# Earlier gate logits, choice and scatters in a linear-attention stage, and eight result buffers with two write queues in the last block

## What was changed

In the linear-attention stage rows are transposed in the even slot rather than the odd one, the gate logits follow for image n-4 rather than n-5, and TensorE's waits on shared PSUM follow suit. The choice of a group is made in one piece, behind the projection's copy, in the slot where it was counted before; count and placement come three slots sooner, the latter behind the row normalisation, and every scatter comes 14 slots behind rather than 17. The slot list is three shorter. In the last block the results have eight buffers, laid over `xf`, which is free by then; GpSimd's queue writes the odd groups and SyncE's the even ones; ScalarE waits for no write; and TensorE does 44 unneeded transposes ahead of the last ones.

```diff
--- before.py
+++ after.py
@@ -901,6 +901,7 @@
     TOGETHER = 4
     GROUPS = TILES // TOGETHER
     SCORE, PROJECT, HEADS, TURN, MISC = 0, 4, 5, 6, 7
+    LATER = 14
 
     with stage(nc, "linear") as (sb, sem):
         full = sb("full", [128, 2, 2, N])
@@ -988,7 +989,7 @@
         def runs(n):
             return 0 <= n < IMAGES
 
-        SLOTS = range(-6, 4 * GROUPS + 17)
+        SLOTS = range(-6, 4 * GROUPS + LATER)
 
         with nc.Block() as block:
             @block.sync
@@ -1054,8 +1055,8 @@
                         root(n - 3, spread, rstd, spread_ready, eps_added, rstd_ready)
                     if odd and runs(n + 2):
                         add_bias(n + 2)
-                    if 0 <= s - 17 < TILES:
-                        scatter(s - 17)
+                    if 0 <= s - LATER < TILES:
+                        scatter(s - LATER)
 
             @block.tensor
             def _(pe):
@@ -1063,8 +1064,7 @@
                     pe.wait_ge(in_normed, n + 1)
                     if n >= 7:
                         pe.wait_ge(rowsT_ready, n - 6)
-                    if n >= 8:
-                        pe.wait_ge(logits_taken, n - 7)
+                        pe.wait_ge(logits_taken, n - 6)
                     if n >= 1:
                         pe.wait_ge(in_ready, n)
                     if n >= 5:
@@ -1091,8 +1091,8 @@
                         pe.wait_ge(vaug_ready, n)
                     if n >= 4:
                         pe.wait_ge(tokens_ready, n - 3)
-                    if n >= 9:
-                        pe.wait_ge(counts_read, (n - 9) // 2 + 1)
+                    if n >= 7:
+                        pe.wait_ge(counts_read, (n - 7) // 2 + 1)
                     for a in range(2):
                         mm = nc.tensor.matmul(ps[:, MISC, a * 128:(a + 1) * 128],
                                               xf[:, n * N + a * 128:n * N + (a + 1) * 128], w["v"][:],
@@ -1145,8 +1145,7 @@
                         pe.wait_ge(normedT_ready, n)
                     if n >= 3:
                         pe.wait_ge(rowsT_ready, n - 2)
-                    if n >= 4:
-                        pe.wait_ge(logits_taken, n - 3)
+                        pe.wait_ge(logits_taken, n - 2)
                     for a in range(2):
                         mm = nc.tensor.transpose(ps[:, TURN, a * 128:(a + 1) * 128], normed[:, a], ident)
                     mm.then_inc(normed_turned, 1)
@@ -1154,8 +1153,8 @@
                 def project_out(n):
                     pe.wait_ge(normedT_ready, n + 1)
                     pe.wait_ge(vaug_ready, min(n + 3, IMAGES))
-                    if n >= 6:
-                        pe.wait_ge(counts_read, (n - 6) // 2 + 1)
+                    if n >= 4:
+                        pe.wait_ge(counts_read, (n - 4) // 2 + 1)
                     if n >= 1:
                         pe.wait_ge(tokens_ready, n)
                     for a in range(2):
@@ -1169,15 +1168,14 @@
                     pe.wait_ge(in_ready, min(n + 7, IMAGES))
                     if n >= 1:
                         pe.wait_ge(rowsT_ready, n)
-                    if n >= 2:
-                        pe.wait_ge(logits_taken, n - 1)
+                        pe.wait_ge(logits_taken, n)
                     for a in range(2):
                         mm = nc.tensor.transpose(ps[:, TURN, a * 128:(a + 1) * 128], rows[:, 2 * n + a, 0:C], ident)
                     mm.then_inc(rows_turned, 1)
 
                 def gate_logits(n):
                     pe.wait_ge(rowsT_ready, n + 1)
-                    pe.wait_ge(normedT_ready, min(n + 4, IMAGES))
+                    pe.wait_ge(normedT_ready, min(n + 3, IMAGES))
                     if n >= 1:
                         pe.wait_ge(logits_taken, n)
                     for a in range(2):
@@ -1191,8 +1189,8 @@
                     pe.wait_ge(chosen_ready, g + 1)
                     if g == 0:
                         pe.wait_ge(counts_cast, 1)
-                    pe.wait_ge(vaug_ready, min(2 * g + 9, IMAGES))
-                    pe.wait_ge(tokens_ready, min(2 * g + 6, IMAGES))
+                    pe.wait_ge(vaug_ready, min(2 * g + 7, IMAGES))
+                    pe.wait_ge(tokens_ready, min(2 * g + 4, IMAGES))
                     own = chosen[:, g % 2]
                     wide = TOGETHER * E3
                     nc.tensor.matmul(ps[:, MISC, 0:wide], before16[:], own.rearrange("p t e -> p (t e)"), start=True,
@@ -1219,17 +1217,17 @@
                             turn_in(n + 2)
                         if runs(n - 2):
                             turn_normed(n - 2)
-                        if s % 4 == 0 and 0 <= s // 4 - 4 < GROUPS:
-                            count(s // 4 - 4)
+                        if runs(n - 4):
+                            turn_rows(n - 4)
                     else:
+                        if s % 4 == 1 and 0 <= s // 4 - 3 < GROUPS:
+                            count(s // 4 - 3)
                         if runs(n - 2):
                             project_out(n - 2)
                         if runs(n + 1):
                             project_v(n + 1)
                         if runs(n - 4):
-                            turn_rows(n - 4)
-                        if runs(n - 5):
-                            gate_logits(n - 5)
+                            gate_logits(n - 4)
                         if runs(n - 1):
                             turn_heads(n - 1)
 
@@ -1294,11 +1292,11 @@
                             take_normed(n - 2)
                         if runs(n + 1):
                             take_keys(n + 1)
+                        if runs(n - 4):
+                            take_rows(n - 4)
                     else:
                         if runs(n - 4):
-                            take_rows(n - 4)
-                        if runs(n - 5):
-                            take_logits(n - 5)
+                            take_logits(n - 4)
 
             @block.vector
             def _(dve):
@@ -1425,11 +1423,7 @@
                 link(nc.vector.tensor_scalar(base[:, 0, :], consts["tile"][:, 0:E3], float(REGION), None, ALU.mult))
                 for s in SLOTS:
                     n, odd = s // 2, s % 2
-                    g = s // 4 - 4
-                    if s % 4 == 1 and 0 <= g < GROUPS:
-                        place_tokens(g)
-                    if s % 4 in (2, 3) and 0 <= g + 1 < GROUPS:
-                        choose(g + 1, s % 4 == 3)
+                    g = s // 4 - 3
                     if not odd:
                         if runs(n - 3):
                             dve.wait_ge(tokens_ready, n - 2)
@@ -1440,9 +1434,14 @@
                             measure_in(n + 3)
                         if runs(n + 1):
                             take_full(n + 1)
+                        if s % 4 == 0 and 0 <= g < GROUPS:
+                            choose(g, False)
+                            choose(g, True)
                     else:
                         if runs(n + 3):
                             normalise_rows(n + 3, spread_in, rstd_in, rstd_in_ready, in_normed)
+                        if s % 4 == 1 and 0 <= g < GROUPS:
+                            place_tokens(g)
                         if runs(n + 1):
                             take_values(n + 1)
                         if runs(n - 2):
@@ -1968,7 +1967,7 @@
 
 
 def expert_outputs(nc, slots, logits, top, outputs, tile_expert, tile_row, weight, experts, b1_rows, arrived, tokens,
-                   gathered, out_dram, consts, ps):
+                   gathered, result, out_dram, consts, ps):
 
 
 
@@ -1991,14 +1990,20 @@
                              "down_done", "y_ready"))
         token_ready, gap_ready, exp_ready, sums_ready = (
             sem(n) for n in ("token_ready", "gap_ready", "exp_ready", "sums_ready"))
-        TURN, UP, DOWN, BIAS, LAST = 0, 2, 4, 7, 6
-        result = sb("result", [128, 4, 512])
+        TURN, UP, DOWN, BIAS, SPARE, LAST = 0, 2, 4, 7, 0, 6
+        WARM = 44
         read_back = [sem(f"read_back{g}") for g in range(8)]
         written = [sem(f"written{g}") for g in range(8)]
         added, last_turned, taken = (sem(n) for n in ("added", "last_turned", "taken"))
 
         def inside(s):
             return s < S3
+
+        def write(queue, g):
+            queue.wait_ge(taken, g + 1)
+            queue.dma_start(out_dram[2 * g:2 * g + 2].rearrange("b c h w -> c b (h w)"),
+                            result[:, 512 * g:512 * g + 512].rearrange("p (b n) -> p b n", b=2))\
+                .then_inc(written[g], 16)
 
         with nc.Block() as block:
             @block.gpsimd
@@ -2012,6 +2017,8 @@
                         out_offset=bass.IndirectOffsetOnAxis(ap=token[:, s % BODY:s % BODY + 1], axis=0),
                         in_=y[:, s % BODY, :], in_offset=None, bounds_check=TOKENS - 1,
                         oob_is_err=False).then_inc(stored[s % BODY], 16)
+                for g in range(1, 8, 2):
+                    write(pool, g)
```

(15 more changed lines are left out.)

## The program it belongs to

```python
    def causal_linear_attn(q, k, v, eps=EPS):
        q = jax.nn.relu(q) + eps
        k = jax.nn.relu(k) + eps
        k_cum = jnp.cumsum(k, axis=2)
        ctx = jnp.cumsum(k[..., :, None] * v[..., None, :], axis=2)
        d_inv = 1.0 / jnp.einsum('bhnd,bhnd->bhn', q, k_cum)
        return jnp.einsum('bhnd,bhnde,bhn->bhne', q, ctx, d_inv)
...
    logits = xt @ Ws + bs
    probs = jax.nn.softmax(logits, axis=-1)
    prob_max = jnp.max(probs, axis=-1)
    routes = jnp.argmax(probs, axis=-1)
...
    out = jnp.einsum('te,etd->td', onehot, y)
    out = out * prob_max[:, None]
...
    t = t + _L3_attn_ref(_ln_t(t), L3_attn_Wq, L3_attn_Wk, L3_attn_Wv, L3_attn_Wo, L3_attn_bo)
    t = t + _L3_ffn_ref(_ln_t(t), L3_ffn_Ws, L3_ffn_bs, L3_ffn_W1, L3_ffn_b1, L3_ffn_W2, L3_ffn_b2)
    x = _from_tokens(t, x)
```

## Baseline

| what | value |
| --- | --- |
| median of 3 runs | 866.24 us (864.35 to 866.54) |
| profiled execution, span | 863.2 us (this one execution; it has no separate time beside its span) |
| TensorE, VectorE, ScalarE, GpSimd busy | 80%, 71%, 48%, 49% of the span |
| 590 to 730 us, attention slots: TensorE, VectorE, ScalarE, GpSimd busy | 115.62, 95.45, 83.17, 87.77 of 140 us |
| 730 to 760 us, drain of that stage: the same | 10.74, 17.03, 3.73, 22.96 of 30 us |
| 851 to 863.2 us, result writes: the same | 8.21, 7.22, 4.78, 0.00 of 12.2 us |

### Its profile

One profiled execution on the slowest core, in us unless ns is written; L12 is line 12 of the kernel. 1 busy time (PEld: TensorE's weight loads), 2 busy tenths in 40 slices (PEclk: granted clock), 3 DMA queues, 4 the chain that ended last, 5 costly groups with the idle time before them and its releaser, 6 DMA issues. The chain is left out here.

```text
span 863.2 us, 21250 instructions
## 1 busy us (share of the span) xinstructions
PE 688.5 (80%) x7173; PEld 521.9 (60%) x7173; DVE 612.1 (71%) x1648; ACT 418.2 (48%) x829; POOL 424.5 (49%) x560
## 2 busy tenths in 40 slices
PE   0658899999999999997746998784988787359994
PEld 0234566666666666665545887762666666349993
DVE  3765578788877777876598888767567776647764
ACT  0355466665655544553264666520766666134442
POOL 0236102222227888879405777702555787724551
PEclk9979999999999999999566999985999999669995
DMA  6740000000000000000001222413400000122216
GB/s 175 225 164 1 2 3 2 3 3 3 2 3 4 3 15 15 21 16 21 25 1 34 53 53 54 47 7 106 119 2 2 14 17 17 53 68 72 65 46 195
DMA packets 42316, 37.39 MB, mean 43 GB/s; under 512 B 8947, under 2 KB 34536, under 8 KB 42212
## 3 DMA queue, kind: packets, MB, share of 16 engines
q1 hardware_dynamic: 35300, 24.55, 10.0%
q0 software_dynamic: 4800, 9.40, 4.8%
q10 hardware_dynamic: 2112, 2.10, 0.8%
HBM read 26.76 MB, written 9.46 MB: 42 GB/s over the span
## 5 line engine op out<-in xcount | busy, mean ns | idle before, releaser
L782 DVE TENSOR_REDUCE attend_negmax<-ps 128x4 f32<-128x1024 f32 (+1 forms) x128 | 139.6, 1090 | 82.9 <-PE ps L586 82.2
L729 ACT ACTIVATE attend_prob<-ps 128x1024 f32<-128x1024 f32 (+1 forms) x128 | 110.7, 865 | 137.2 <-PE ps L596 137.2
L586 PE MATMUL ps<-attend_key,attend_query 32*128 32x256 f32 (+2 forms) x1024 | 124.8, 360 | 12.8 <-DVE attend_negmax L782 11.6
L596 PE MATMUL ps<-attend_query,attend_key 32*128 32x256 f32 (+2 forms) x1024 | 124.6, 359 | 1.1 <-ACT attend_prob L729 1.0
L586 PEld LDWEIGHTS ps<-attend_key,attend_query 32*128 32x128 f32 x1024 | 79.6, 184 | 53.5 <-issue 45.7
L1777 POOL DMA_INDIRECT sums_xs<-table,sums_source x79 | 76.6, 969 | 56.8 <-DVE sums_source L1710 33.0
L596 PEld LDWEIGHTS ps<-attend_query,attend_key 32*128 32x128 f32 x1024 | 88.3, 184 | 2.3 <-issue 2.2
L1495 PE MATMUL ps<-sums_xT,sums_own 128*128 128x128 f32 x632 | 84.0, 279 | 0.0
L1495 PEld LDWEIGHTS ps<-sums_xT,sums_own 128*128 128x128 f32 x632 | 78.3, 195 | 0.0
L522 POOL TENSOR_SCALAR attend_rstd<-attend_spread 128x2 f32<-128x2 f32 x32 | 7.5, 234 | 130.7 <-DVE attend_spread L837 130.7
L1838 ACT ACTIVATE sums_hidden<-ps 128x512 f32<-128x512 f32 x79 | 47.2, 597 | 34.2 <-PE ps L1495 34.1
(11 more groups left out here) (346 smaller groups left out, 1616.7 us busy)
## 6 DMA issues: line engine op xcount, KB each, us to landing
attend_query<-attend_negmaxT SPq DMA_DIRECT2D x512, 0.5 KB
w<-in_L_ffn_w SPq DMA_DIRECT2D x1, 4096.0 KB, 27.9
expert_xs<-slots SPq DMA_DIRECT2D x39, 64.5 KB, 1.9
x<-in_x ACTq DMA_DIRECT2D x4, 512.0 KB, 8.3
table<-rows SPq DMA_DIRECT2D x16, 128.0 KB
experts<-in_L_ffn_W SPq DMA_DIRECT2D x1, 2048.0 KB, 8.7
experts<-in_L_ffn_W SPq DMA_DIRECT2D x4, 512.0 KB, 9.6
rows<-outputs SPq DMA_DIRECT2D x8, 256.0 KB, 4.9
```

The costliest lines, as they stand in the source:

```text
L586: return nc.tensor.matmul(ps[:, SCORE + i, at:at + width], query[rows, n % 3, odd, a * 128:(a + 1) * 128], key[rows, n % 3, odd, from_:fro ...
L596: return nc.tensor.matmul(ps[:, KEY_SCORE + i, at:at + width], key[rows, n % 3, odd, b * 128:(b + 1) * 128], query[rows, n % 3, odd, from_ ...
L729: nc.scalar.activation(of_pair(t // 4, t % 4)[:, :, 0:wide], ps[:, KEY_SCORE:KEY_SCORE + 2, 0:wide], ACT.Exp).then_inc(prob_ready, 1)
L782: last = nc.vector.tensor_reduce(out=negmax[:, s % 2, 0:4].rearrange("p (a r) -> p r a", a=2), in_=ps[:, SCORE:SCORE + 2, 0:2 * width].rea ...
```

## Expected

The prediction took the linear-attention stage, whose slots are chains of waits between engines, and the last writes to set the end. Gains of 2.2 + 3.5 + 0.5 = 6.2 us gave 860 us, range 852 to 870 us.

## Timing with the edit

The kernel needs nearly the same time, 0.5% more.

The changed kernel takes 869.95 us (median of 9 runs, 868.76 to 874.35) against 866.24 us (median of 9 runs beside it, 863.34 to 869.30); the ratio is 1.005, 95% interval 1.0034 to 1.0065. It is slower by some 4 us. The two profiled executions differ by 4.7 us (867.9 and 863.2), enough to lay the loss out stretch by stretch.

A forecast was written before the change was run, and what follows sets the result against it.

The forecast's parts named there:

- Scatters leave the drain and the fills become what ends last: Linear stage's drain: three slots fewer take three scatters out, 3.8 us; the blank fills then end last.
- The fills come 1 us sooner, since one choice chain fewer lies behind the last rows: Linear stage's end: one choice chain less brings the blank fills, 751.00 to 759.4, forward by some 1 us.
- 2.2 us of gain from 760.6 for the scatters and 758.4 for the fills: Linear stage's end: last scatter plus about 2 us of landing ended near 760.6; 2.2 us taken from the difference.
- The choice behind the projection's copy frees the keys: Linear slots: ScalarE's keys waited 2.39 us against 0.82; up to 1.6 us a group, 0.4 kept, 3.5 in all.
- The dropped wait gives 0.5 us: Last block: ScalarE waited 1.22 us for a write, but VectorE's additions set the pace; 0.5 us counted.
- GpSimd's queue "may issue later": Last block's writes: GpSimd's queue may issue later; no size of its own beside the 0.5 us counted there.
- The way to slower that it named: Linear slots: TensorE order stalls even slots up to 1 us, net 10 us in 16 images, 873 us; slower 0.20.
- Choice, count and placement all fall in one slot pair: Linear slots: named among the costs set against up to 1.6 us a group, leaving 0.4 us a group.

The follow-up runs named there:

- queues exchanged: The changed kernel with GpSimd writing groups 0, 2, 4, 6 and SyncE 1, 3, 5, 7; median 870.49 us, ratio to before 1.0045.
- the two parts alone: The kernel before with only the change's linear-attention part (867.05 us, ratio 1.0008), and with only its last-block part (867.50 us, ratio 1.0021).

## Review

### Why the prediction was wrong

The prediction was 860 us, from three gains: 2.2 us at the end of the linear stage, 3.5 us in its slots, 0.5 us in the last block. The kernel takes 869.95 us against 866.24.

**The main cause is where count and placement were put.** They now stand at the head of the odd slot, ahead of the output projection and the turning of the heads, right behind the choice. TensorE waits for VectorE's choice, counts, waits until VectorE has read the counts, and only then projects. The waits of TensorE from 600 to 740 us show it (waiting line, what it waited for, total us, times, longest): the projection (L1162, L1161) behind the reading of the counts, and the count (L1196) behind the choice. First the kernel before, then the changed one:

```profile
PE ps L1162 <- DVE linear_risen L1393: 2.1, 2, 1.2
```

```profile
PE ps L1161 <- DVE linear_risen L1391: 3.3, 6, 0.6
PE ps L1196 <- DVE linear_chosen L1384: 1.9, 2, 1.2
```

In one slot near the stage's end this stretched TensorE's way from the transposed rows to the turned heads to 4.26 us. With count and placement moved behind the heads' work in the same slot, and only TensorE's waits on the shared PSUM bank moved with them, both waits are gone from that view, the same way took 1.35 us, and the linear stage (from its first score eviction to the first VectorE work of the next stage) took 153.0 instead of 157.5 us. The whole kernel's ratio to the one before fell from 1.005 to 1.0002, which is 4.2 us. So this place costs 4.4 us by the traces, more than the whole loss. Executions of the changed stage vary by 1.5 us, and the one with count behind lies 4.2 us below the shortest of them. With count behind, the change in the stage is worth 2.8 us against the kernel before (153.0 against 155.8), by one trace.

**The second cause is GpSimd's write queue, 2.3 us.** From the last ScalarE copy to the end it took 4.96 us, with all writes on SyncE 2.66 us, and before 2.62 us. Half of the writes on GpSimd are no help, as the block can't close until GpSimd's DRAIN, the instruction with which an engine closes a block, is done: it ended at 867.6 us, 1.5 us behind SyncE's arrival at 866.1. The remaining 0.8 us is the later issue and landing of the write. From the last ScalarE copy to the end the time stayed at 4.97 us with SyncE writing the last group and GpSimd the one before, so it isn't the last write's queue but that GpSimd had a recent write at all.

**The third is smaller: the 44 unneeded transposes, 0.9 us in one landing.** With them the last scatter of expert results took 2.97 us to land, without them 2.09 us; the prediction had no term for them. In the whole time this isn't settled: the ratio to before was 1.0036 without them and 1.005 with them, and the intervals overlap.

The steps of the prediction, one by one:

- *Scatters leave the drain and the fills become what ends last: right in kind, wrong in size.* GpSimd's last scatter ended at 758.06 us, its DRAIN at 761.4, and the fills at 761.93, with SyncE at the block's end at 763.5. The stage now ends with the fills. But the prediction took three scatters, 3.8 us, out of the drain, and the last one started only 0.5 us sooner (757.09 instead of 757.57), as it waited for the late rows and placement. With count and placement behind the heads it started at 753.42.
- *The fills come 1 us sooner, since one choice chain fewer lies behind the last rows: this step failed.* They started at 753.55 instead of 751.00 us. The chain is indeed shorter: from the end of the last rows to the fills it took 6.4 us rather than 7.2. But the last rows themselves came 3.4 us later (747.2 instead of 743.8 us), as these rows show, first before, then changed:

```profile
743.21 0.60 DVE L1322 TENSOR_SCALAR rows<-tokens,linear_spread,linear_rstd 128x128 f32<-128x128 f32 x2 [1.61 <-POOL linear_rstd L1032]
```

```profile
746.58 0.60 DVE L1320 TENSOR_SCALAR rows<-tokens,linear_spread,linear_rstd 128x128 f32<-128x128 f32 x2
```

  The count and placement of the last group but two had held up TensorE on the way there: the heads were turned at 737.76 instead of 734.91 us. With that taken away the last rows were ready at 743.4 us, though the next group's placement still stood right ahead of them on VectorE. The prediction read the chain's own length and took its start as given. Instead of 2.2 us of gain, the next stage began 1.7 us later in the profiled execution (763.78 against 762.05).
- *2.2 us of gain from 760.6 for the scatters and 758.4 for the fills: the sum left out a landing.* It added 2 us of landing to the last scatter and none to the fills. Before, the last fill's instruction ended at 759.4 us, but SyncE came to the block's end only at 761.3. With fills 1 us sooner and nothing else, the gain would have been some 1.5 us, an estimate from 761.8 (GpSimd's DRAIN) less 760.3.
- *The choice behind the projection's copy frees the keys: right in mechanism, without yield.* The sum took 0.4 us a group in eight groups, which is 3.2 and not 3.5 us. Waits by engine from 603 to 732 us (waiting line, what it waited for, total us, times, longest), first of the kernel before:

```profile
ACT linear_key L1248 <- DVE linear_full L1332: 18.4, 11, 3.1
DVE rows L1322 <- POOL linear_rstd L1032: 17.2, 11, 2.0
ACT linear_prob L1242 <- PE ps L1110: 16.2, 17, 1.2
```

  then of the changed kernel:

```profile
ACT linear_prob L1240 <- PE ps L1110: 21.0, 21, 1.3
DVE linear_vaug L1340 <- PE ps L1097: 13.5, 10, 3.8
...
PE ps L1173 <- ACT linear_normedT L1267: 8.5, 10, 0.9
DVE linear_full L1330 <- PE ps L1084: 5.4, 5, 1.9
```

  The keys' 18.4 us have fallen to 4.7 us. In their place TensorE waits 8.5 us ahead of the transposed rows, and the score evictions wait 4.8 us more for TensorE. From the first score eviction to the last it took 122.6 us after 122.2: the 3.5 us of gain were 0. With count and placement behind the heads it took 120.8 us, so 1.8 us of the gain went to their place.
- *The dropped wait gives 0.5 us: right in size, its cause not told apart.* From the first addition of the tail to the last copy's end it took 10.42 us after 10.93. Over all traces it took 9.99 to 10.53 us without the wait and with the 44 transposes, 10.78 us without both, and 10.93 and 11.82 us with the wait and without the transposes.
- *GpSimd's queue "may issue later": named, and priced at nothing.* It cost 2.3 us. The trace before held the clue, in the closing line of the linear stage's block:

```profile
L993 POOLq DRAIN  x1: 9481/9481/9481, 752.3 to 752.3; - x1
...
L993 SPq DRAIN  x1: 7/7/7, 761.3 to 761.3; - x1
```

  There too GpSimd's DRAIN came last: it ended at 761.8 us (752.3 plus 9.5), 3.2 us behind the end of the last scatter's instruction, when SyncE had already arrived at 761.3. The prediction took that gap for a landing of 2 us.
- *The way to slower that it named,* transposed rows that stall every even slot by up to 1 us, has the stall right (0.85 us) and the consequence wrong: the slots became 0.4 us longer over the 16 images instead of 10 us. With the transposed rows left where the change put them, the place of count and placement alone decided over 4.4 us. No run put the transposed rows back alone, so what their stall costs by itself isn't shown.
- *"Choice, count and placement all fall in one slot pair" was named, and lay within what was held back from the slots' gain.* In fact the placement comes four slots sooner, not three, into the count's own slot, and the count follows the choice at once; in the kernel before the choice was finished in the slot ahead of the count's. This is the term that was too small: it cost 4.4 us.

The Trainium skill, "DMA: Bandwidth & Descriptors", section "Issuing engines are not separate DMA queues", says that DMAs from different engines run on the same 16 DMA engines, and that issuing from several saves only issue time; this case agrees, as SyncE alone issued and landed all eight with an end of 2.66 us. The Trainium skill, "PSUM — Partial Sum Buffer", section "Engine vs sequencer instructions", says that a drain waits for its engine to go fully idle; the 4.4 us of DRAIN behind a write of 0.7 us are in keeping with that, though no run shows what GpSimd was still doing.

What stays open: the two parts alone cost 0.7 us and 1.8 us by their ratios, 2.5 us together, and the whole 4.3 us. The intervals are wide enough to hold both, and no run tells whether the parts hurt each other. Nor does a run tell count from placement.

### What to carry to other kernels

In a software pipeline, try a short operation with a round trip to another engine at the end of its slot, behind what the next slot waits for: here the same work at the head cost 4.4 us over eight groups. A direct write on GpSimd's queue near the end of a block was paid for with GpSimd's DRAIN, which ended 3.6 to 4.3 us behind the end of the writing instruction, while SyncE's queue, where it carried all the writes, had one landed in 2.2 us (median); the second queue gained nothing here. When a wait disappears from the trace, look for the wait that has taken its place, and judge by the length of the slots and not by the wait.

### What the runs showed of the hardware

A block's end waits for GpSimd's DRAIN, and behind a DMA issued by GpSimd that takes long. Counted from the end of the last such instruction, it ended 3.1 to 3.4 us later behind the last scatter of the linear stage in seven traces and 3.9 us in the eighth (queues exchanged), 3.6 to 3.7 us behind the last direct write where GpSimd wrote the last group (four traces), and 4.3 us where it wrote the one before. SyncE's own DRAIN takes 7 ns.

The last scatter of expert results took 2.6 to 3.1 us to land in the five traces with 44 transposes of 128x128 on TensorE beside it, which touch none of its data, and 2.1 us in the three traces without them. Why is not shown.
